# CoPE lookups: the table laid out with queries as rows, so that the numbers of one pick lie side by side

## The chip, the cores and the metric

The kernel runs on the 8 cores of one Trainium2 chip. Two cores share a batch of the input: each computes the layer for its batch and returns its half of the rows. The metric is the time of the slowest core in microseconds. Engines: TensorE (PE, with its weight loads as PEld), VectorE (DVE), ScalarE (ACT), GpSimd (POOL) and SyncE (SP), which issues most DMAs.

## The reference, cut to what matters

One decoder layer: self attention, cross attention with CoPE, a mixture of experts. The change touches only the cross attention:

```python
def cope(query, attn_logits, pos_emb):
    gates = jax.nn.sigmoid(attn_logits)
    pos = jnp.flip(jnp.cumsum(jnp.flip(gates, axis=-1), axis=-1), axis=-1)
    pos = jnp.minimum(pos, npos_max - 1)
    pos_ceil, pos_floor = jnp.ceil(pos).astype(jnp.int32), jnp.floor(pos).astype(jnp.int32)
    logits_int = jnp.einsum('bhqd,dn->bhqn', query, pos_emb)
    logits_ceil = jnp.take_along_axis(logits_int, pos_ceil, axis=-1)
    logits_floor = jnp.take_along_axis(logits_int, pos_floor, axis=-1)
    w = pos - pos_floor
    return logits_ceil * w + logits_floor * (1.0 - w)
logits = jnp.einsum('bhqd,bhkd->bhqk', Q, K) / sqrt(d)
scores = jax.nn.softmax(logits + cope(Q, logits, pos_emb), axis=-1)
out = jnp.einsum('bhqk,bhkd->bhqd', scores, V)
```

On each core there are 16 heads, 1,024 queries and 1,024 keys, 32 numbers a head, 64 positions.

## The kernel before

`build_cope_attention` takes two thirds of the time. It works through 32 quads (a head and half of its queries, `QUAD` = 512 queries); a quad has 4 tiles of 128 queries, 128 tiles in all, each against all 1,024 keys in blocks of 128.

The lookup is done without a gather. For every query and every key block, the interpolated value is a piecewise linear function of the position. Its coefficients (14 numbers, `WIDTH`, out of 16 kept) depend on the query and on an anchor, one of 16 places on the axis of positions. `tables` (L1108) makes them for a whole quad: a matmul of the `knots` (16 numbers `m` times 16 anchors `a`) with the queries, in two parts n of 128 rows each, in fp32r. ACT copies each part out of PSUM (`keep_table`, L1271, 128 x 512 numbers). SP stores them in DRAM (`send_tables`, L1029) and reads them back (`load_table`, L1038) in eight DMAs, one for each `l`: the 128 partitions of `table` are 8 values of `l`, the query's place in a group of eight, times 16 anchors. Rows of other `l` are zero (memset once). The tile is `[128, 8 l, 14 m, 64]`; the last dimension counts the groups of eight queries (16 a tile).

For each (query, key block), the anchor is known as a digit. The digits go through DRAM too (L1043) and come back spread over the partitions (`load_hot`, L1054); DVE compares them with each partition's own digit and gets `hot`, a one-hot matrix (`compare`, L1418). `pick` (L1152) then selects: for each of the 16 groups `h` of a tile, one fp32 matmul with `hot[:, h, :]` (128 x 128) as weights and the 112 table numbers of that group (8 `l` x 14 `m`) as the moving operand. It writes 112 columns of `pick_ps` for the rows (key block, place in the group), `m` outer in steps of 32 numbers and `l` inner in runs of 8. After 12 of the 16 picks PE turns the peak of an earlier tile (L1195).

The order of a tile n is written out by hand:

- PE, step n: `turn_anchor` (t = 3), `shift(n-2)`, `tables(i+2)` (t = 2 and 3), `gates(i+1)` (t = 0 and 1), `values(n-3)`, `logits(n-1)`, `places(i+1)` (t = 2, L1128), `add_start(n-1)`, `add_middle(n-1)`, `add_rest(n-1)` (L1188), `pick(n+1)`.
- DVE, step n: `mux(n)` (L1427) when the picks of n are done, the products of tile n, `compare` and `merge` and `near` by t, `top(n-1)` (L1466), `top_row(n-1)` (L1472) when the peak is turned, `recip(n-3)`. `pick(n+1)` may start when the products of n are all but done, since `pick_ps` is there once.
- POOL: the sums of the products (L1549, seven a tile), and between them `link` (L1529, three in each of t = 1 and 2) and `spread` (L1539). `places` waits for the last link.
- SP, step of quad i: digits for tile 2, queries of quad i+2, keys, digits for tile 3, then the digits of quad i+1 out and in, `send_tables(i+2)`, `load_table(i+2)`, values `load_v` (L1023), and in the next step again the digits for tile 2. The digits of a quad's tile 2 thus stand directly behind a table load and a `c_v` load.

A table loaded in quad i is first read in quad i+2.

Of the kernel before, what the change touches and what calls it, by code (L numbers as in the profile page):

```python
# [16 lines left out]
U8 = mybir.dt.uint8  # L17
ALU = mybir.AluOpType
ACT = mybir.ActivationFunctionType
# [19 lines left out]
QT = 128  # L39
QUAD = 4 * QT  # L40

WIDTH = 14
# [865 lines left out]
def build_cope_attention(nc, q_parts, k_parts, v_heads, pos_emb, digit_rows, table_rows, reach, ident_dram):  # L908
# [7 lines left out]
    with ExitStack() as ctx:  # L916
        sb, ps, sem, sems = allocators(nc, ctx)
# [3 lines left out]
        ones = sb("c_ones", [128, 128])  # L921
        emb, slopes, bends = (sb(f"c_{n}", [128, 80]) for n in ("emb", "slopes", "bends"))
        knots_whole, knots = sb("c_knotswhole", [128, 16, 16]), sb("c_knots", [128, 16, 16], F32R)
        digit_row, digit = sb("c_digitrow", [1, 128]), sb("c_digit", [128, 1])
        thresholds = sb("c_thresholds", [128, len(BENDS)])
        q = [sb(f"c_q{r}", [128, QUAD], F32R) for r in range(3)]
        k = [sb(f"c_k{r}", [128, SEQ], F32R) for r in range(2)]
# [5 lines left out]
        anchor_rows = sb("c_anchorrows", [128, QUAD], U8)  # L933
        digits = [sb(f"c_digits{x}", [128, 16, 128], U8) for x in range(2)]
        table_sb = [sb(f"c_tablesb{n}", [128, QUAD]) for n in range(2)]
        table = [sb(f"c_table{s}", [128, 8, WIDTH, 64]) for s in range(2)]
        hot = [sb(f"c_hot{x}", [128, 16, 128]) for x in range(2)]
        total = [sb(f"c_total{x}", [128, 8, QT]) for x in range(2)]
        start_at = [sb(f"c_start{x}", [128, 2, QT], F32R) for x in range(2)]
# [6 lines left out]
        pick_ps = ps("c_pickps", [128, 4, 16, 32])  # L946
        score_ps = ps("c_scoreps", [128, 8, QT])
        gate_ps = ps("c_gateps", [128, QUAD])
# [7 lines left out]
        s_tablerows, s_tableload, s_digitrows = (sem(f"c_s{n}") for n in ("tablerows", "tableload", "digitrows"))  # L956
# [44 lines left out]
        @block.sync  # L1001
        def _(sp):

            def load_q(i):

                after(sp, s_logit, 4 * i - 8)
                rows = slice(i // 2 * D_HEAD, (i // 2 + 1) * D_HEAD)
                for part in range(2):
                    q_rows = q_parts[part, rows, (i % 2) * QUAD:(i % 2 + 1) * QUAD].unsqueeze(0).to_broadcast([2, D_HEAD, QUAD])
                    sp.dma_start(q[i % 3][part * 64:(part + 1) * 64, :].bitcast(F32), q_rows).then_inc(s_q[i % 3], 16)  # L1010

            def load_k(head):

                after(sp, s_logit, 8 * head - 8)
                rows = slice(head * D_HEAD, (head + 1) * D_HEAD)
                for turn in range(2):
                    sp.dma_start(k[head % 2][turn * 64:(turn + 1) * 64, :].bitcast(F32), k_parts[:, rows, :]).then_inc(s_k[head % 2], 16)

            def load_v(i, s):

                head = i // 2
                after(sp, s_pv, 4 * i - 4)
                sp.dma_start(v[s][:, :, 0:D_HEAD], v_heads[bass.ds(head, 1)].rearrange("a p c d -> (a p) c d")).then_inc(s_v[s], 16)  # L1023

            def send_tables(i, s):

                for n in range(2):
                    sp.wait_ge(s_tablesb, 2 * i + n + 1)
                    sp.dma_start(table_rows[s, n * 128:(n + 1) * 128, :], table_sb[n][:, :]).then_inc(s_tablerows, 16)  # L1029

            def load_table(i, s):

                after(sp, s_pickps, 4 * i - 4)
                sp.sem_inc(s_tablefree, 1)
                sp.wait_ge(s_tablerows, 32 * (i + 1))
                src = table_rows[s].rearrange("(m a) (l x) -> l a m x", a=16, l=8)
                for l in range(8):
                    sp.dma_start(table[s][l * 16:(l + 1) * 16, l, :, :], src[l, :, 0:WIDTH, :]).then_inc(s_tableload, 16)  # L1038

            def send_digits(i, s):  # L1040

                sp.wait_ge(s_anchorsb, i + 1)
                sp.dma_start(digit_rows[s].rearrange("t p j -> p t j"), anchor_rows[:, :].rearrange("p (t j) -> p t j", t=4))\  # L1043
                    .then_inc(s_digitrows, 16)

            def load_hot(i, s, t):

                x = t % 2
                after(sp, s_hot, 4 * i + t - 1)
                if t == 0:  # L1050
                    sp.sem_inc(s_hotfree, 1)
                    sp.wait_ge(s_digitrows, 16 * (i + 1))
                src = digit_rows[s, t].rearrange("(l h) j -> l (h j)", l=8).unsqueeze(1).to_broadcast([8, 16, 2048])
                sp.dma_start(digits[x][:, :, :], src).then_inc(s_hotload[x], 16)  # L1054

            def step(i, s):
                load_hot(i, s, 2)
                if i + 2 < QUADS:
                    load_q(i + 2)
                if s == 0 and i + 2 < QUADS:  # L1060
                    load_k(i // 2 + 1)
                load_hot(i, s, 3)
                if i + 1 < QUADS:
                    send_digits(i + 1, 1 - s)
                    load_hot(i + 1, 1 - s, 0)
                    load_hot(i + 1, 1 - s, 1)
                if i + 2 < QUADS:
                    send_tables(i + 2, s)
                    load_table(i + 2, s)
                if i + 1 < QUADS:  # L1070
                    load_v(i + 1, 1 - s)

            sp.dma_start(ident[:, :], ident_dram).then_inc(s_const, 16)
            sp.dma_start(emb[:, 8:8 + NPOS], pos_emb.unsqueeze(0).to_broadcast([4, D_HEAD, NPOS])).then_inc(s_const, 16)
            load_q(0)
            load_k(0)
            load_q(1)
            sp.wait_ge(s_blank, 4)
            load_v(0, 0)
            send_tables(0, 0)  # L1080
            send_digits(0, 0)
            load_hot(0, 0, 0)
            load_hot(0, 0, 1)
            load_table(0, 0)
            send_tables(1, 1)
            load_table(1, 1)
            for i in range(QUADS):
                step(i, i % 2)

        @block.tensor  # L1090
        def _(pe):
# [8 lines left out]
            def tables(i, n):  # L1100

                if n == 0:
                    pe.wait_ge(s_q[i % 3], 32 * (i // 3 + 1))
                    after(pe, s_gate, 8 * i)
                else:
                    pe.wait_ge(s_tablesb, 2 * i + 1)
                    after(pe, s_anchorsb, i)
                nc.tensor.matmul(gate_ps[:, :], knots[:, 8 * n:8 * n + 8, :].rearrange("p m a -> p (m a)"), q[i % 3][:, :],  # L1108
                                 start=True, stop=True).then_inc(s_tableps, 1)

            def gates(i, n):

# [26 lines left out]
            def pick(n, between):  # L1139

                i, s, t, x = where(n)
                pe.wait_ge(s_hot, n + 1)
                if t == 0:
                    pe.wait_ge(s_tableload, 128 * (i + 1))
                after(pe, s_prod, PRODUCTS * n - 1)
                for h in range(16):
                    if h == 12:
                        between()
                    if h == 8:
                        after(pe, s_prod, PRODUCTS * n)  # L1150
                    r = h % 4
                    mm = nc.tensor.matmul(pick_ps[:, h // 4, 0:WIDTH, r * 8:(r + 1) * 8], hot[t % 2][:, h, :],  # L1152
                                          table[s][:, :, :, t * 16 + h].rearrange("p l m -> p m l"), start=True, stop=True)
                mm.then_inc(s_pickps, 1)

            def logits(n):
# [107 lines left out]
        def _(act):  # L1264
            act.wait_ge(s_init, 6)

            def keep_table(i, n):

                act.wait_ge(s_tableps, 2 * i + n + 1)
                after(act, s_tablerows, 32 * i)  # L1270
                nc.scalar.activation(table_sb[n][:, :].rearrange("p (l x) -> p l x", l=8), gate_ps[:, :].rearrange("p (x l) -> p l x", l=8),  # L1271
                                     ACT.Copy).then_inc(s_tablesb, 1)

            def gate(i, s, n):

# [79 lines left out]
        def _(dve):  # L1355
            nc.vector.memset(ones[:, :], 1.0).then_inc(s_init, 1)
            nc.vector.memset(knots_whole[:, :, :], 0.0).then_inc(s_init, 1)
            for k, (_, _, _, knot, _, _) in enumerate(BENDS):
                ins = nc.vector.memset(thresholds[:, k:k + 1], knot)
# [11 lines left out]
            dve.wait_ge(s_edge, 3)  # L1371
            for m in range(2):
                at = 10 + 2 * m
                nc.vector.tensor_tensor(knots_whole[:, 2 * m, :], emb[:, at:at + 61:4], bends[:, at - 1:at + 60:4], ALU.subtract)
                nc.vector.tensor_scalar(knots_whole[:, 2 * m + 1, :], slopes[:, at - 2:at + 59:4], 0.5, None, ALU.mult)
            for k in range(10):
                ins = nc.vector.tensor_scalar(knots_whole[:, 4 + k, :], bends[:, 5 + k:5 + k + 61:4], 0.5, None, ALU.mult)
            ins.then_inc(s_edge, 1)
            dve.wait_ge(s_edge, 4)
            nc.vector.tensor_copy(knots[:, :, :], knots_whole[:, :, :]).then_inc(s_edge, 1)  # L1380
# [589 lines left out]
def build_decoder_layer(nc, a):  # L1970

    def scratch(name, shape, dt=F32):
        return nc.dram_tensor(name, shape, dt).ap()
# [5 lines left out]
    z_t, z_sums = scratch("t_zt", [B, D, SEQ]), scratch("t_zsums", [B, 128, D])  # L1979
    x_rows, out_rows, ident = a["x"].rearrange("b s d -> (b s) d"), a["out"].rearrange("b s d -> (b s) d"), a["ident"]  # L1980

    digit_rows, table_rows = scratch("t_digits", [2, 4, 128, 128], U8), scratch("t_tables", [2, 256, QUAD])

    def cross_place(i, s, t):
        head = i // 2
# [68 lines left out]
```

## Time and profile before

| | us |
|---|---|
| median of 3 runs | 2843.08 (2840.35 to 2922.37) |
| the profiled execution | 2862.27 |
| its span, slowest core (6) | 2860.6 |
| spans of the 8 cores | 2824.6 to 2860.6 |

The page of the profiled execution begins:

```profile
span 2860.6 us, 35544 instructions; the slowest of 8 cores (2824.6 to 2860.6 us)
PE 2595.5 (91%) x12080; PEld 1950.0 (68%) x12080; DVE 1803.0 (63%) x3146; ACT 1207.4 (42%) x2046; POOL 1510.1 (53%) x1323
...
PE   8794999987649999999999999999999999999944
PEld 3572555544438888888888888888888888888721
DVE  1234454533337777777777777777777777777634
ACT  0141333331144555555555555544555455545310
POOL 0002333310047677767767777776777777776422
PEclk8786999998869999999999999999999999999966
DMA  7332111113221121112111121111211112111041
```

The second line gives each engine's busy time, its share of the span and its instructions. Below it are 40 slices of the span, each digit a busy share in tenths; PEclk is the clock that TensorE was granted, in tenths of full speed. The even stretch from the 12th slice to the 38th is the CoPE attention.

### The profile page before, as it was taken

What the parts mean: (1) busy time and instruction counts of PE and PEld (TensorE: products, weight loads), DVE (VectorE), ACT (ScalarE), POOL (GpSimd) and SP (SyncE); (2) the same over time, 40 slices, a digit from 0 to 9 for tenths busy, and PEclk for the clock granted to TensorE, in tenths of its full rate; (3) what the DMA queues carried; (4) which work ended last, traced back from release to release, by engine and by line L of the source; (5) the groups of instructions that cost most, each with busy time, mean ns of one, the idle gap of its engine ahead of it and who ended that gap; (6) DMA issues with size and microseconds to landing.
All of it is one profiled execution on the core that took longest, in us unless ns stands there. A gap on an engine that the chain in (4) does not pass through costs nothing. (4 is left out here: it accounts for less than half of the span.)

```text
span 2860.6 us, 35544 instructions; the slowest of 8 cores (2824.6 to 2860.6 us)
## 1 busy us (share of the span) xinstructions
PE 2595.5 (91%) x12080; PEld 1950.0 (68%) x12080; DVE 1803.0 (63%) x3146; ACT 1207.4 (42%) x2046; POOL 1510.1 (53%) x1323
## 2 busy tenths in 40 slices
PE   8794999987649999999999999999999999999944
PEld 3572555544438888888888888888888888888721
DVE  1234454533337777777777777777777777777634
ACT  0141333331144555555555555544555455545310
POOL 0002333310047677767767777776777777776422
PEclk8786999998869999999999999999999999999966
DMA  7332111113221121112111121111211112111041
GB/s 174 81 85 86 57 55 56 56 26 118 69 62 37 48 61 51 44 37 61 50 49 44 37 64 51 45 44 44 64 48 40 44 54 60 45 37 38 15 132 63
DMA packets 278658, 166.97 MB, mean 58 GB/s; under 512 B 212930, under 2 KB 225986, under 8 KB 278478
## 3 DMA queue, kind: packets, MB, share of 16 engines
q1 hardware_dynamic: 260046, 162.60, 20.2%
q10 hardware_dynamic: 18432, 2.11, 0.5%
q8 instruction: 96, 1.57, 0.2%
q14 instruction: 84, 0.69, 0.1%
HBM read 117.14 MB, written 47.45 MB: 58 GB/s over the span
## 5 line engine op out<-in xcount | busy, mean ns | idle before, releaser
L1549 POOL TENSOR_TENSOR c_total<-c_total,c_over 128x384 f32<-128x384 f32 (+3 forms) x896 | 833.4, 930 | 480.3 <-DVE c_over L1452 368.7
L1152 PE MATMUL c_pickps<-c_table,c_hot 128*128 128x112 f32 x4096 | 827.8, 370 | 29.1 <-DVE c_hot L1418 17.1
L1152 PEld LDWEIGHTS c_pickps<-c_table,c_hot 128*128 128x128 f32 x4096 | 777.5, 207 | 106.6 <-DVE c_hot L1418 52.1
L1300 ACT ACTIVATE c_over<-c_place,c_thresholds 128x384 f32<-128x384 f32 (+4 forms) x1024 | 550.7, 606 | 199.5 <-PE c_scoreps L1179 198.5
L1452 DVE TENSOR_TENSOR c_over<-c_over,c_pickps 128x384 f32<-128x384 f32 (+3 forms) x896 | 341.1, 449 | 0.0
L1427 DVE COPY_PREDICATED c_pickps<-c_upper,c_pickps 128x256 f32<-128x256 uint32 (+1 forms) x256 | 199.8, 826 | 174.8 <-PE c_pickps L1152 174.8
L1539 POOL TENSOR_TENSOR c_place<-c_place 128x1024 f32<-128x1024 f32 (+1 forms) x128 | 267.2, 2109 | 64.2 <-DVE c_place L1412 64.2
L1529 POOL TENSOR_TENSOR c_place<-c_place 128x512 f32<-128x512 f32 x192 | 244.6, 1274 | 49.8 <-ACT c_place L1283 31.2
L1214 PEld LDWEIGHTS c_softps<-c_v,c_probs 128*128 128x128 f32 x2048 | 250.8, 193 | 12.2 <-issue 1.1
L694 POOL CAST a_q<-a_q 128x1024 fp32r<-128x1024 f32 x15 | 15.6, 1043 | 455.8 <-DMA a_k<-t_ka 455.8
L676 ACT ACTIVATE a_probs<-a_turnedps 128x1024 f32<-128x1024 f32 x128 | 131.0, 1024 | 281.6 <-PE a_turnedps L570 281.6
L1214 PE MATMUL c_softps<-c_v,c_probs 128*128 128x33 f32 x2048 | 241.8, 273 | 0.7 <-ACT c_o L1315 0.7
L1179 PE MATMUL c_scoreps<-c_over,c_ident 128*128 128x512 f32 x512 | 240.3, 591 | 0.0
L621 DVE TENSOR_REDUCE a_max<-a_peakps 128x1 f32<-128x1024 f32 x128 | 153.6, 1222 | 117.0 <-PE a_peakps L557 116.4
L1472 DVE TENSOR_REDUCE c_rowmax<-c_softps 128x1 fp32r<-128x128 f32 x128 | 37.3, 292 | 252.2 <-PE c_softps L1195 252.2
L1188 PE MATMUL c_scoreps<-c_total,c_ident 128*128 128x512 f32 x384 | 185.5, 592 | 0.0
L1308 ACT ACTIVATE c_probs<-c_scoreps 128x1024 f32<-128x1024 f32 x128 | 130.8, 1022 | 129.2 <-PE c_scoreps L1201 129.2
L1418 DVE TENSOR_SCALAR c_hot<-c_digits,c_digit 128x2048 f32<-128x2048 uint8 x128 | 175.5, 1371 | 13.6 <-DMA c_digits<-t_digits 13.1
L1315 ACT ACTIVATE c_o<-c_softps,c_rden 128x32 f32<-128x32 f32 x128 | 36.8, 287 | 348.1 <-DVE c_rden L1478 348.1
L1277 ACT ACTIVATE c_place<-c_gateps 128x512 f32<-128x512 f32 x256 | 151.7, 593 | 70.6 <-PE c_gateps L1119 70.6
L1450 DVE TENSOR_TENSOR c_over<-c_over,c_pickps 128x512 f32<-128x512 f32 x256 | 163.2, 677 | 0.0
L1466 DVE TENSOR_REDUCE c_peak<-c_scoreps 128x128 f32<-128x1024 f32 x128 | 155.5, 1215 | 7.2 <-PE c_scoreps L1188 0.7
(213 smaller groups left out, 3550.6 us busy)
## 6 DMA issues: line engine op xcount, KB each, us to landing
c_digits<-t_digits SPq DMA_DIRECT2D x128, 256.0 KB
t_tables<-c_tablesb SPq DMA_DIRECT2D x64, 256.0 KB, 3.9
c_table<-t_tables SPq DMA_DIRECT2D x256, 56.0 KB, 2.3
a_q<-t_qa SPq DMA_DIRECT2D x16, 512.0 KB
a_k<-t_ka SPq DMA_DIRECT2D x16, 512.0 KB
c_q<-t_qb SPq DMA_DIRECT2D x64, 128.0 KB
c_k<-t_kb SPq DMA_DIRECT2D x32, 256.0 KB
t_kb<-m_out SPq DMA_DIRECT2D x16, 256.0 KB, 3.5
```

Source lines behind the costliest of these rows:

```text
L1152: mm = nc.tensor.matmul(pick_ps[:, h // 4, 0:WIDTH, r * 8:(r + 1) * 8], hot[t % 2][:, h, :], table[s][:, :, :, t * 16 + h].rearrange("p l ...
L1179: mm = nc.tensor.matmul(score_ps[:, 4 * half:4 * half + 4, :], ident[:, :], over[x][:, 16 + 4 * half:20 + 4 * half, :], start=False, stop= ...
L1188: mm = nc.tensor.matmul(score_ps[:, 4 * half:4 * half + 4, :], ident[:, :], total[x][:, 4 * half:4 * half + 4, :], start=False, stop=True)
L1214: mm = nc.tensor.matmul(soft_ps[:, 256:256 + D_HEAD + 1], probs[x][:, key, :], v[s][:, key, :], start=(key == 0), stop=(key == 7))
L1300: nc.scalar.activation(over[x][:, at:at + keys, :], place[s][:, key:key + keys, t * QT:(t + 1) * QT], ACT.Relu, scale=sign, bias=threshold ...
L1418: nc.vector.tensor_scalar(hot[x][:, :, :], digits[x][:, :, :], digit[:, :], None, ALU.is_equal).then_inc(s_hot, 1)
L1427: ins = nc.vector.copy_predicated(pick_ps[:, :, at:at + width, :], far.unsqueeze(2).to_broadcast([128, 4, width, 32]), pick_ps[:, :, at + ...
L1450: nc.vector.tensor_tensor(part, part, picked(col, keys)[:, :, blocks, :], ALU.mult).then_inc(s_prod, 1)
L1452: nc.vector.tensor_tensor(a, a, picked(col, keys), ALU.mult).then_inc(s_prod, 1)
L1529: nc.gpsimd.tensor_tensor(place[s][:, slot, :], place[s][:, slot, :], place[s][:, prev, :], ALU.add).then_inc(s_chain, 1)
L1539: nc.gpsimd.tensor_tensor(a, place[s][:, 4:5, cols].to_broadcast([128, keys, 256]), a, op).then_inc(s_placed, 1)
L1549: nc.gpsimd.tensor_tensor(a, a, b, ALU.add).then_inc(s_add, 1)
```

## The change

The table gets queries as rows. `tables` turns the matmul round: the queries of one tile are the weights, the knots (now stored anchor outer, number inner) the moving operand of 256 columns, two matmuls for each part instead of one of 512 columns. A table row in DRAM is then one query with its 256 numbers, 14 numbers of one anchor side by side. `table` in SBUF becomes `[128, 64, 8 l, 14 m]`: the 112 numbers of a pick are contiguous. The eight DMAs of `load_table` write runs of 14 numbers (56 bytes) where they wrote runs of 64 (256 bytes). `pick` reads its operand contiguously, `l` outer and `m` inner, and so writes PSUM in that order: after every number a step of 32. The copy of ACT is in order. The setup writes `knots_whole` through a view with the other strides.

```diff
+        whole_of = knots_whole[:, :, :].rearrange("p a m -> p m a")
...
-        table = [sb(f"c_table{s}", [128, 8, WIDTH, 64]) for s in range(2)]
+        table = [sb(f"c_table{s}", [128, 64, 8, WIDTH]) for s in range(2)]
...
-                    sp.dma_start(table_rows[s, n * 128:(n + 1) * 128, :], table_sb[n][:, :]).then_inc(s_tablerows, 16)
+                    sp.dma_start(table_rows[s, 2 * n:2 * n + 2].rearrange("t q am -> q t am"), table_sb[n][:, :].rearrange("q (t am) -> q t am", t=2))\
+                        .then_inc(s_tablerows, 16)
...
-                src = table_rows[s].rearrange("(m a) (l x) -> l a m x", a=16, l=8)
+                src = table_rows[s].rearrange("t (h l) (a m) -> l a (t h) m", l=8, a=16)
                 for l in range(8):
-                    sp.dma_start(table[s][l * 16:(l + 1) * 16, l, :, :], src[l, :, 0:WIDTH, :]).then_inc(s_tableload, 16)
+                    sp.dma_start(table[s][l * 16:(l + 1) * 16, :, l, :], src[l, :, :, 0:WIDTH]).then_inc(s_tableload, 16)
...
-                nc.tensor.matmul(gate_ps[:, :], knots[:, 8 * n:8 * n + 8, :].rearrange("p m a -> p (m a)"), q[i % 3][:, :],
-                                 start=True, stop=True).then_inc(s_tableps, 1)
+                for t in range(2):
+                    mm = nc.tensor.matmul(gate_ps[:, t * 256:(t + 1) * 256], q[i % 3][:, (2 * n + t) * QT:(2 * n + t + 1) * QT],
+                                          knots[:, :, :].rearrange("p a m -> p (a m)"), start=True, stop=True)
+                mm.then_inc(s_tableps, 1)
...
-                    mm = nc.tensor.matmul(pick_ps[:, h // 4, 0:WIDTH, r * 8:(r + 1) * 8], hot[t % 2][:, h, :],
-                                          table[s][:, :, :, t * 16 + h].rearrange("p l m -> p m l"), start=True, stop=True)
+                    mm = nc.tensor.matmul(pick_ps[:, h // 4, 0:WIDTH, r * 8:(r + 1) * 8].rearrange("p m l -> p l m"), hot[t % 2][:, h, :],
+                                          table[s][:, t * 16 + h, :, :], start=True, stop=True)
...
-                nc.scalar.activation(table_sb[n][:, :].rearrange("p (l x) -> p l x", l=8), gate_ps[:, :].rearrange("p (x l) -> p l x", l=8),
-                                     ACT.Copy).then_inc(s_tablesb, 1)
+                nc.scalar.activation(table_sb[n][:, :], gate_ps[:, :], ACT.Copy).then_inc(s_tablesb, 1)
...
-    digit_rows, table_rows = scratch("t_digits", [2, 4, 128, 128], U8), scratch("t_tables", [2, 256, QUAD])
+    digit_rows, table_rows = scratch("t_digits", [2, 4, 128, 128], U8), scratch("t_tables", [2, 4, 128, 256])
```

## Rows read from the trace of the kernel before

**Rows 1.** Busy times of a stretch; after the engines clock, DMA share, GB/s.

```profile
1500.00:1700.00 200.00, 198.13 (x1003) 163.57 (x1002) 153.34 (x275) 105.75 (x180) 142.83 (x132) 0.99 0.15 45
```

**Rows 2.** Timeline of PE: start us, duration us, line, what, shapes, idle before.

```profile
829.20 6.98 PE L1152 MATMUL c_pickps<-c_table,c_hot 128*128 128x112 f32 x32 [8.79 <-DMA c_table<-t_tables]
...
1503.44 4.77 PE L1152 MATMUL c_pickps<-c_table,c_hot 128*128 128x112 f32 x24
...
1513.01 1.07 PE L1128 MATMUL c_gateps<-c_place,c_before 128*128 128x512 f32 x2
...
1517.43 1.88 PE L1188 MATMUL c_scoreps<-c_total,c_ident 128*128 128x512 f32 x4
1519.14 4.79 PE L1152 MATMUL c_pickps<-c_table,c_hot 128*128 128x112 f32 x24
...
1541.24 1.87 PE L1214 MATMUL c_softps<-c_v,c_probs 128*128 128x33 f32 x16
1542.94 1.09 PE L1161 MATMUL c_scoreps<-c_q,c_k 128*128 128x128 f32 x8
1543.87 0.45 PE L1119 MATMUL c_gateps<-c_q,c_k 128*128 128x512 f32 x1
...
1548.14 4.79 PE L1152 MATMUL c_pickps<-c_table,c_hot 128*128 128x112 f32 x24
1552.75 0.29 PE L1195 MATMUL c_softps<-c_ident,c_peak 128*128 128x128 f32 x1
...
1562.02 4.77 PE L1152 MATMUL c_pickps<-c_table,c_hot 128*128 128x112 f32 x24
```

**Rows 3.** Busy times of the first picks, columns as in rows 1.

```profile
829.00:834.00 5.00, 4.80 (x22) 4.83 (x23) 0.00 (x0) 0.00 (x0) 0.00 (x0) 0.50 0.29 72
```

**Rows 4.** Groups by line: busy us, mean ns of one, idle before and releaser.

```profile
L1466 DVE TENSOR_REDUCE c_peak<-c_scoreps 128x128 f32<-128x1024 f32 x128 | 155.5, 1215 | 7.2 <-PE c_scoreps L1188 0.7
L621 DVE TENSOR_REDUCE a_max<-a_peakps 128x1 f32<-128x1024 f32 x128 | 153.6, 1222 | 117.0 <-PE a_peakps L557 116.4
...
L1271 ACT ACTIVATE c_tablesb<-c_gateps 128x512 f32<-128x512 f32 x64 | 38.1, 595 | 158.2 <-PE c_gateps L1108 158.2
...
L1289 ACT ACTIVATE c_anchorrows<-c_gateps 128x512 uint8<-128x512 f32 x32 | 19.1, 597 | 54.6 <-PE c_gateps L1136 54.6
```

**Rows 5.** Timeline of SP, columns as in rows 2 (time is that of issuing).

```profile
1594.54 3.77 SPq L1038 DMA_DIRECT2D c_table<-t_tables  x8
1598.35 0.57 SPq L1023 DMA_DIRECT2D c_v<-t_vb  x1
1598.96 0.59 SPq L1054 DMA_DIRECT2D c_digits<-t_digits  x1
```

**Rows 6.** DMA queues from 1600 to 1601.5 us: packets, MB, share of 16 engines.

```profile
q1 hardware_dynamic: 1062, 0.17, 70.1%
```

**Rows 7.** DMA queue and one DMA issue (KB, us to landing) of the page.

```profile
q1 hardware_dynamic: 260046, 162.60, 20.2%
...
t_tables<-c_tablesb SPq DMA_DIRECT2D x64, 256.0 KB, 3.9
```

**Rows 8.** Instructions on c_digits, 1500 to 1617 us: min/median/max ns, first, last start.

```profile
L1418 DVE TENSOR_SCALAR c_hot<-c_digits,c_digit x8: 1277/1286/1485, 1505.1 to 1608.4; 128x2048 f32<-128x2048 uint8 x8
```

**Rows 9.** Timeline of DVE, columns as in rows 2.

```profile
1540.85 1.56 DVE L1427 COPY_PREDICATED c_pickps<-c_upper,c_pickps 128x256 f32<-128x256 uint32 x2 [1.28 <-PE c_pickps L1152]
...
1553.08 0.29 DVE L1472 TENSOR_REDUCE c_rowmax<-c_softps 128x1 fp32r<-128x128 f32 x1 [1.98 <-PE c_softps L1195]
...
1554.72 1.56 DVE L1427 COPY_PREDICATED c_pickps<-c_upper,c_pickps 128x256 f32<-128x256 uint32 x2 [1.28 <-PE c_pickps L1152]
```

**Rows 10.** Timeline of POOL, columns as in rows 2.

```profile
1514.02 6.61 POOL L1549 TENSOR_TENSOR c_total<-c_total,c_over 128x512 f32<-128x512 f32 x7 [2.08 <-DVE c_over L1452]
...
1544.87 7.42 POOL L1549 TENSOR_TENSOR c_total<-c_total,c_over 128x512 f32<-128x512 f32 x7 [2.91 <-DVE c_over L1452]
...
1558.74 3.31 POOL L1549 TENSOR_TENSOR c_total<-c_total,c_over 128x512 f32<-128x512 f32 x3 [2.40 <-DVE c_over L1452]
```

More of the change, by code:

```diff
@@ L1373, in _ @@
                 at = 10 + 2 * m
-                nc.vector.tensor_tensor(knots_whole[:, 2 * m, :], emb[:, at:at + 61:4], bends[:, at - 1:at + 60:4], ALU.subtract)
-                nc.vector.tensor_scalar(knots_whole[:, 2 * m + 1, :], slopes[:, at - 2:at + 59:4], 0.5, None, ALU.mult)
+                nc.vector.tensor_tensor(whole_of[:, 2 * m, :], emb[:, at:at + 61:4], bends[:, at - 1:at + 60:4], ALU.subtract)
+                nc.vector.tensor_scalar(whole_of[:, 2 * m + 1, :], slopes[:, at - 2:at + 59:4], 0.5, None, ALU.mult)
             for k in range(10):
-                ins = nc.vector.tensor_scalar(knots_whole[:, 4 + k, :], bends[:, 5 + k:5 + k + 61:4], 0.5, None, ALU.mult)
+                ins = nc.vector.tensor_scalar(whole_of[:, 4 + k, :], bends[:, 5 + k:5 + k + 61:4], 0.5, None, ALU.mult)
             ins.then_inc(s_edge, 1)
```

## The prediction, made before the changed kernel was timed

> **What bounds the kernel now.** I read the page first: its slices show one long even stage, the CoPE attention, for two thirds of the 2,860.6 us. The busy times of a stretch inside it show TensorE (PE) at 99%, VectorE (DVE) at 77%, GpSimd (POOL) at 71%, the DMA engines at 15%, at a granted clock of 0.99 [rows 1]. A busy PE may still be a waiting one, so I looked at PE's timeline for what lies between two groups of picks. The picks of one tile start at 1503.44, those of the tile four later at 1562.02: a quad of four tiles takes 58.58 us, and PE shows next to no gap in it [rows 2]. PE sets the pace, so a nanosecond off a PE instruction counts here until another engine takes over.
>
> A pick matmul is fp32 and is recorded twice. Twelve picks, 24 records, run from 1548.14 to 1552.75: 0.192 us a record of 112 columns [rows 2]. Its neighbours are faster for more work: eight records of 128 columns from 1542.94 to 1543.87 are 0.116 us each, 16 of 33 columns from 1541.24 to 1542.94 are 0.106 each, and four of 512 columns (fp32, L1188, 1517.43 to 1519.14) are 0.43 each, 0.84 ns a column [rows 2]. At that rate 112 columns stream in 0.094 us. So the pick spends 0.098 us on something that is neither columns nor the weight load. The start of the stage says that it is not the array: 32 records from 829.20 take 6.98 us with the tail of the last, at most 0.218 each, most of them at a granted clock of 0.50, the lower level, against 0.192 at the upper one [rows 2, 3]. A cost set by the array's clock would halve. What is left is the memory at either end: the reads, where every one of the 112 numbers lies alone (256 or 3,584 bytes from the next), or the writes to PSUM, in runs of 8 with 14 jumps.
>
> **The change, part by part.**
> Picks, reads: the 112 numbers of a pick become contiguous, as in all the fast neighbours. I take 0.111 us a record, the middle of the 0.106 and 0.116 above. 32 records a tile × 0.081 = 2.6 us a tile, 10.4 us a quad.
>
> Picks, writes: PSUM is now written with a jump of 128 bytes after every number instead of after eight. No row shows a matmul that writes so. From below it costs nothing. From above: if the 14 jumps of today cause the whole 0.098, a jump costs 7 ns and 112 cost 0.78 us a record. The nearest rows are other accesses to PSUM with jumps: ACT copies 512 numbers out of PSUM in steps of 8 in 595 ns (L1271) and in order in 597 (L1289); DVE reduces 1,024 numbers with a step of 128 in 1,215 ns and contiguous in 1,222 [rows 4]. Jumps in PSUM are free there at about 1 ns a number, and a pass of the pick would write one in 0.84 ns. I take zero.
>
> Against this stands a rule of the Trainium skill (Advanced Engine Details and Errata, PSUM Cachelines): PSUM lines hold two fp32 values, and a non-contiguous pattern significantly slows a matmul. Today's writes come in runs of eight, so this trace neither shows nor excludes it. [...]
>
> Tables: `tables` issues two matmuls of 256 columns for one of 512. Their columns are the same and two records at the 0.11 floor fit in the 0.22 us of one; I take 0, and if one weight load shows, 64 × 0.11 = 7 us. The ACT copy keeps its 595 ns [rows 4]. The stores go from 128 to 256 packets, 0.15 us more at the rate below, once per store, on a wait that PE does not see. The edge copies in the setup are the same instructions with other strides, a few hundred ns once.
>
> Table load: SP issues the same eight DMAs, but their runs go from 1,792 of 256 bytes to 8 × 16 × 64 = 8,192 of 56 bytes a quad. Today they take about 4 us, paced by issuing (eight in 3.77 us) [rows 5]. No row has a 56-byte run. Nearest is `c_v`, 1,024 runs of 128 bytes: in the 1.5 us in which it moves, 1,062 packets pass with the 16 engines 70.1% busy, 708 a us, or 1,010 were they all busy [rows 6]. So X, the transfer of one table, is 8192/1010 = 8.1 us, or 11.6 us at 708 a us; from below, eight issues of 0.57 us (that of the `c_v` DMA) are 4.6; from above, the page's mean packet (260,046 packets in 20.2% of 16 spans = 35.6 ns) × 512 packets an engine = 18.2 us [rows 5, 7]. I take 8.1.
>
> Who waits for it? The table itself is read a quad later, no matter. But behind it on SP's queue stand `c_v` and the digits for the tile after next (L1054), whose compare stalls DVE. Now: first table DMA at 1594.54, digits issued at 1598.96, and their compare at 1608.4, 13.9 us after the first [rows 5, 8]. The digits are 256 KB; a store of that size lands 3.9 us after its issue [rows 7], so I let them land at 1602.9, 8.3 after the first table DMA. Of this 3.8 is X of today; the rest stays, so digits arrive at X + 4.5. One pick group lies between, 2.6 us shorter afterwards, so the compare is due at 11.3 and the slack is 6.8 − X: a stall of 1.3 us, less about 0.5 that DVE can absorb (next part). I book 0.8 us a quad.
>
> DVE: what a faster pick triggers. From the start of the mux (1540.85) DVE works without a gap to 1551.10, and waits for `turn_peak` [rows 9]. The picks start 7.29 us after the mux and the next mux comes 6.58 after that (1548.14, 1554.72). Afterwards the whole is 7.29 + 6.58 − 2.6 = 11.3 us, `turn_peak` is at 7.29 + 24 × 0.111 = 10.0, and DVE, free at 10.25, is done with rowmax and reciprocal at 10.7. It idles 0.6 us instead of over 3: near the bound, not over it. The pick's own wait on the products keeps its distance, as both ends count from the mux.
>
> POOL: its gaps now are 2.91 us before the sums of one tile, 2.40 before the next and 2.08 before the third [rows 10]. In between it works 11.5 us (sums and links, 1544.87 to 2.40 before 1558.74), and a tile will last 11.3. `places` on PE (1513.01) needs the links; they end 1.08 us ahead of it (2.08 before 1514.02, so 1511.94) [rows 2, 10]. Two shorter tiles move PE up by 5.2 us, POOL by only its 2.40 gap: the links are late by 5.2 − 2.4 − 1.1 = 1.7 us, once a quad.
>
> Sum: 58.6 − 10.4 + 0.8 + 1.7 = 50.7 us a quad, 7.9 less, over 31 quads (the first one runs in part at the low clock) −245 us. At the start the first pick waits 8.79 us for its table [rows 2], 4 us longer, and the next digits stand behind two tables: +8. Together −237 on the profiled execution's 2862.3 us: 2625. That execution is 19 us above the median of 2843.1, so 2606; I say 2605.
>
> **The rivals.**
> (a) The writes take over. If each write to a line of its own costs what each read does now, a record stays at 0.192 us, a quad at 58.6, and the longer table fits (X = 8.1 against a slack of 9.4): 2843 + 8, about 2850, no change. This is the skill's rule above as a mechanism. For it: the same 112 lonely numbers are now on the write side, and matmuls accumulate there in two passes. Against: [rows 4], and the write has 0.84 ns per number. Chance 0.15; that part of the gain goes, 2740 to 2786, another 0.06.
> (b) The jumps were the limit all along: each of 112 costs 7 ns, a record 0.88 us, 22 us more a tile, the kernel about twice as long. Any price between 0.098 and that is slower too. Chance 0.07.
> (c) On the other side by the transfers: the table holds up the digits. Place: the wait of L1418 for `c_digits` in the first tile of each quad. At the mean packet's 35.6 ns X is 18.2, the stall 18.2 − 6.8 − 0.5 = 10.9 us, a quad 48.2 + 1.7 + 10.9 = 60.8: +2.2 × 31 + 8, about 2919. It decides from X = 16 us, 31 ns a packet and engine, where the stall eats the 8.7 us left of the gain. For it: 4.6 times as many packets, in the shortest runs; against: the 128-byte rows are at half of that. Chance 0.08.
> (d) DVE or POOL gives back more than I book, as both will be over 80% busy; this widens my case upward, it makes no case of its own.
>
> **How the numbers follow.** My case has 0.64. Its own range: with no stall on POOL or digits and all of 10.4 a quad 2843 − 322 + 8 = 2529; with X = 11.6 (stall 4.3) and 7 us for the table matmuls a quad of 54.2 gives 2843 − 136 + 15 = 2722; with 20 us more for (d), 2740. The whole range takes in (a): 2530 to 2865, holding 0.85. Faster by over 2% (below 2786; 2% is about what a measurement can tell): 0.64 + 0.06 = 0.70. Same: 0.15. Slower: 0.07 + 0.08 = 0.15.
>
> **What would show it.** Reads right, writes free: a pick record at 0.11 us, 24 of them in 2.7 us instead of 4.61. (a): 4.61 stays. (b): well above. Digits: `DVE c_hot <- DMA c_digits` about once a quad, 1 us each; (c): 10 us each. POOL: `PE c_gateps L1128 <- POOL c_place`, 1.7 us a quad. DVE's wait for `turn_peak` (1.98 us in that tile) shrinks to under 0.5 us. The share of the DMA engines rises from 15% to about 25. I would be wrong most simply if the 0.098 us is not the reads.

## The result: no gain, 0.7% slower

The changed kernel takes 2864.8 us (median of 4 executions, 2860.8 to 2930.2) against 2843.3 before: 1.007 times as long, with a 95% interval of 1.005 to 1.010. That is no change by the 2% measure, but beyond its noise a small loss, where 2605 was forecast. Some executions of any of these kernels, the 2930.2 among them, fall into a slower state with a lower granted clock; the ratios, and the times of the experiments below, leave them out, and the changed kernel takes 2862 us without them.

The first lines of the page after and its slices:

```profile
span 2865.9 us, 35672 instructions; the slowest of 8 cores (2802.4 to 2865.9 us)
PE 2440.4 (85%) x12144; PEld 1771.8 (62%) x12144; DVE 1828.5 (64%) x3146; ACT 1210.2 (42%) x2046; POOL 1476.0 (52%) x1323
...
PEclk9888999989679898999888998889988899889976
DMA  7432111113122232223222232222322223211041
...
q1 hardware_dynamic: 473038, 162.60, 25.6%
```

PE is busy for 155 us less than before and the span is not shorter. The granted clock shows eights in the long stage, where there were nines. The DMA queue moves the same bytes in 473,038 packets instead of 260,046 [rows 7], and is busy for 25.6% of the span instead of 20.2%.

The picks did what they should. Groups by line, after:

```profile
L1156 PE MATMUL c_pickps<-c_table,c_hot 128*128 128x112 f32 x4096 | 496.9, 277 | 41.2 <-DVE c_hot L1421 21.8 <-DMA c_table<-t_tables 16.1 <-DVE c_over L1453 3.2
```

PE's timeline after, over three tiles (start us, duration us, line, what, idle before), shows where it went:

```profile
1523.25 2.93 PE L1156 MATMUL c_pickps<-c_table,c_hot 128*128 128x112 f32 x24 [0.42 <-DVE c_hot L1421]
...
1534.64 2.83 PE L1156 MATMUL c_pickps<-c_table,c_hot 128*128 128x112 f32 x24
1537.31 0.27 PE L1199 MATMUL c_softps<-c_ident,c_peak 128*128 128x128 f32 x1
1537.41 1.04 PE L1156 MATMUL c_pickps<-c_table,c_hot 128*128 128x112 f32 x8
1543.21 1.22 PE L1205 MATMUL c_scoreps<-c_negident,c_rowmax 128*128 128x512 f32 x2 [4.75 <-DVE c_rowmax L1475]
1544.23 0.63 PE L1123 MATMUL c_gateps<-c_q,c_k 128*128 128x512 f32 x1
1544.66 3.46 PE L1218 MATMUL c_softps<-c_v,c_probs 128*128 128x33 f32 x16
1547.92 1.95 PE L1165 MATMUL c_scoreps<-c_q,c_k 128*128 128x128 f32 x8
...
1555.24 2.83 PE L1156 MATMUL c_pickps<-c_table,c_hot 128*128 128x112 f32 x24
...
1573.65 2.60 PE L1156 MATMUL c_pickps<-c_table,c_hot 128*128 128x112 f32 x22
```

24 records run from 1534.64 to 1537.31, 0.111 us each, where it was 0.192 [rows 2]. The first tile takes 11.4 us (1523.25 to 1534.64), the second 20.6, the third 18.4. In the second PE stands for 4.75 us, and what follows runs at half speed: the 16 records of `values` need 3.26 us (1544.66 to 1547.92) instead of 1.70 [rows 2]. The busy times of the two stretches, columns as in rows 1, show the granted clock go from 1.00 to 0.50:

```profile
1534.00:1542.00 8.00, 4.46 (x35) 3.82 (x33) 3.60 (x4) 3.51 (x3) 7.02 (x8) 1.00 0.62 78
1543.00:1552.00 9.00, 8.79 (x33) 8.02 (x34) 7.18 (x16) 4.47 (x9) 4.28 (x5) 0.50 0.20 72
```

Averaged over the quads, the distances of the picks are 11.4, 20.2, 15.6 and 12.6 us, 59.8 a quad, against 58.7 before. Left to the picks alone they would be 11.4, 11.3, 13.1 and 12.5: those of before less 2.6 each.

DVE is what PE waits for, and DVE waits for digits. Its waits for them from 1000 to 2600 us (total us, times, longest), before and after:

```profile
DVE c_hot L1418 <- DMA c_digits<-t_digits: 4.7, 10, 0.9
DVE c_hot L1421 <- DMA c_digits<-t_digits: 147.5, 47, 6.9
```

DVE's timeline after:

```profile
1535.15 1.23 DVE L1469 TENSOR_REDUCE c_peak<-c_scoreps 128x128 f32<-128x1024 f32 x1
1540.67 2.29 DVE L1421 TENSOR_SCALAR c_hot<-c_digits,c_digit 128x2048 f32<-128x2048 uint8 x1 [4.30 <-DMA c_digits<-t_digits]
1542.88 0.28 DVE L1475 TENSOR_REDUCE c_rowmax<-c_softps 128x1 fp32r<-128x128 f32 x1
...
1558.57 1.96 DVE L1421 TENSOR_SCALAR c_hot<-c_digits,c_digit 128x2048 f32<-128x2048 uint8 x1 [1.91 <-DMA c_digits<-t_digits]
```

SP's timeline after, the DMAs behind it:

```profile
1524.48 9.17 SPq L1040 DMA_DIRECT2D c_table<-t_tables  x8
1533.69 2.14 SPq L1024 DMA_DIRECT2D c_v<-t_vb  x1
1535.88 0.86 SPq L1056 DMA_DIRECT2D c_digits<-t_digits  x1
1536.78 1.08 SPq L1011 DMA_DIRECT2D c_q<-t_qb  x2
1537.91 1.75 SPq L1018 DMA_DIRECT2D c_k<-t_kb  x2
1539.70 2.66 SPq L1056 DMA_DIRECT2D c_digits<-t_digits  x1
```

The eight table DMAs need 9.17 us to be issued, 1.15 each, against 3.77 [rows 5]; the digits of tile 2 go out 11.4 us after the first of them instead of 4.4. Those of tile 3 stand behind everything, the keys too.

### The profile page after: what moved, and what is told of

Read it like the earlier page. It is cut to its first block and busy times, and to the rows that moved or that the text cites. A ratio compares the mean times of both kernels' runs of the same rounds, so it can differ in the third digit from the quotient of the medians.

```text
span 2865.9 us, 35672 instructions; the slowest of 8 cores (2802.4 to 2865.9 us)
## 1 busy us (share of the span) xinstructions
PE 2440.4 (85%) x12144; PEld 1771.8 (62%) x12144; DVE 1828.5 (64%) x3146; ACT 1210.2 (42%) x2046; POOL 1476.0 (52%) x1323
## 3 DMA queue, kind: packets, MB, share of 16 engines
q1 hardware_dynamic: 473038, 162.60, 25.6%
## 5 line engine op out<-in xcount | busy, mean ns | idle before, releaser
L1552 POOL TENSOR_TENSOR c_total<-c_total,c_over 128x384 f32<-128x384 f32 (+3 forms) x896 | 775.6, 866 | 350.3 <-DVE c_over L1455 238.7
L1156 PEld LDWEIGHTS c_pickps<-c_table,c_hot 128*128 128x128 f32 x4096 | 489.3, 193 | 113.8 <-issue 66.3
L1156 PE MATMUL c_pickps<-c_table,c_hot 128*128 128x112 f32 x4096 | 496.9, 277 | 41.2 <-DVE c_hot L1421 21.8
L1532 POOL TENSOR_TENSOR c_place<-c_place 128x512 f32<-128x512 f32 x192 | 266.2, 1386 | 187.9 <-ACT c_place L1286 169.3
L1218 PEld LDWEIGHTS c_softps<-c_v,c_probs 128*128 128x128 f32 x2048 | 303.4, 229 | 12.1 <-issue 1.4
L1218 PE MATMUL c_softps<-c_v,c_probs 128*128 128x33 f32 x2048 | 294.1, 304 | 0.7 <-ACT c_o L1318 0.7
L676 ACT ACTIVATE a_probs<-a_turnedps 128x1024 f32<-128x1024 f32 x128 | 131.1, 1024 | 284.9 <-PE a_turnedps L570 284.9
L694 POOL CAST a_q<-a_q 128x1024 fp32r<-128x1024 f32 x15 | 15.6, 1041 | 430.6 <-DMA a_k<-t_ka 430.6
L1205 PE MATMUL c_scoreps<-c_negident,c_rowmax 128*128 128x512 f32 x256 | 103.1, 488 | 155.6 <-DVE c_rowmax L1475 155.6
L1175 PE MATMUL c_scoreps<-c_start,c_identr 128*128 128x512 f32 x512 | 186.8, 495 | 0.0
L1165 PE MATMUL c_scoreps<-c_q,c_k 128*128 128x128 f32 x1024 | 175.9, 326 | 0.7 <-ACT c_probs L1311 0.7
L1123 PE MATMUL c_gateps<-c_q,c_k 128*128 128x512 f32 x256 | 152.5, 596 | 17.1 <-ACT c_place L1280 9.0
```

What stands on the lines that cost most here:

```text
L1175: nc.tensor.matmul(score_ps[:, 4 * half:4 * half + 4, :], ident_r[:, :], start_at[x][:, part, :].unsqueeze(1).to_broadcast([128, 4, QT]), ...
L1218: mm = nc.tensor.matmul(soft_ps[:, 256:256 + D_HEAD + 1], probs[x][:, key, :], v[s][:, key, :], start=(key == 0), stop=(key == 7))
L1532: nc.gpsimd.tensor_tensor(place[s][:, slot, :], place[s][:, slot, :], place[s][:, prev, :], ALU.add).then_inc(s_chain, 1)
L1552: nc.gpsimd.tensor_tensor(a, a, b, ALU.add).then_inc(s_add, 1)
```

## The experiments

Theory A, formed from the traces above: the picks' gain is real, and each quad gives it back where a compare waits for digits queued behind the table, and in the low clock after it. Theory B: the gain went into the transfers as such, or into DVE and POOL, and would go anyway.

**One transfer moved.**

```diff
-                load_hot(i, s, 2)            # head of the step, behind table and values
...
                     load_hot(i + 1, 1 - s, 1)
+                    load_hot(i + 1, 1 - s, 2)   # ahead of send_tables, load_table
```

> The changed kernel with one transfer moved: the digits of the next quad's tile 2 are issued ahead of the table load on SP's queue, nothing else. Theory A (the quick picks are real, and a quad loses them again to the digits that stand behind 11 us of table transfer): the second tile of a quad, now about 20 us, falls to 11.3, a quad to 11.4 + 11.3 + 13.3 + 12.4 = 48.4 and at most 51 if the digits of tile 3 are late instead; 2600 to 2690 us in all. Theory B (the time went into the transfer as such, into queues and memory that every engine shares, or into a POOL and a DVE that have no room): the wait only changes its name and the time stays within 2% of 2864.

Measured 2855 us, a ratio of 1.004 (1.002 to 1.006) to the kernel before: no gain, against the forecast of theory A. The second tile is mended and the third pays. The first 24 records of each of three tiles' picks (those of the other 8 are left out):

```profile
1546.31 2.83 PE L1157 MATMUL c_pickps<-c_table,c_hot 128*128 128x112 f32 x24
1557.58 2.83 PE L1157 MATMUL c_pickps<-c_table,c_hot 128*128 128x112 f32 x24
1587.52 2.83 PE L1157 MATMUL c_pickps<-c_table,c_hot 128*128 128x112 f32 x24
```

The second tile takes 11.3 us (1546.31 to 1557.58), as forecast; the third 29.9. Over the stage the third takes 29.8 in quads in which keys are loaded and 18.7 in the others. The keys come over two of the 16 engines: in the changed kernel from 1546 to 1555 us, with little else under way,

```profile
q1 hardware_dynamic: 106, 0.43, 12.1%
```

an eighth of the engines is busy (packets, MB, share). The Trainium skill says why (DMA: Bandwidth & Descriptors, Why a DMA increments its semaphore by 16 and not by 1): a DMA runs on the largest number of engines, up to 16, that divides the slowest dimension of both its access patterns, and the keys' source has 2 there. The trace agrees: 12.1% of 16 engines is 1.9. So theory A as I had put it, one late transfer, fell: the wait belongs to whatever digits come last in the queue.

**Seven of eight table DMAs left out** (`range(8)` in `load_table` becomes `range(1)`, so most of the table stays zero).

> The changed kernel with one of the eight table DMAs (1,024 runs of 56 bytes instead of 8,192); the other seven eighths of the table stay zero, so most lookups give zero, which leaves the instructions as they are. Theory A: with the queue short the digits are in time in their old place, a quad takes 48 to 50 us, 2570 to 2640 in all, about the same as with the digits moved ahead. Theory B with POOL or DVE as the bound: no more than 2% better than 2864.

Measured 2684 us, 0.946 (0.938 to 0.955). Over 2% better, so B with POOL or DVE as the bound is out; but 44 us above the forecast's upper end. Waits from 1000 to 2600 us (total, times, longest), this kernel:

```profile
DVE c_hot L1421 <- DMA c_digits<-t_digits: 43.7, 22, 4.1
...
PE c_gateps L1132 <- POOL c_place L1532: 20.2, 15, 1.6
```

With no table in the way the digits are still late in the quads with keys: quick picks alone had used up that slack too.

**Slow reads, and old writes.** The 2 × 2 of reads and writes. First: the pick reads 112 numbers 256 bytes apart (others than the change reads), and writes as in the change; each line is cut to the operand that differs.

```diff
-  table[s][:, t * 16 + h, :, :]
+  table[s][:, :, :, :].rearrange("p x l m -> p (x l m)")[:, t * 16 + h::64].rearrange("p (l m) -> p l m", l=8)
```

> The changed kernel with all its transfers and its writes, but each pick reads 112 numbers that lie 256 bytes apart in the table (other numbers than the right ones). If the reads set the pick's pace before, a record takes 0.19 us again (24 records in 4.6 us) although the writes are those of the change; if the order of the writes mattered it stays at 0.11 or goes above 0.19. With slow picks the digits have 9.4 us of slack against a transfer of 11 to 12: theory A says a wait of 2 to 3 us in one tile of a quad, of which DVE absorbs most, so 2850 to 2930 us, near the kernel before. If the transfers themselves slowed the engines it would be above 2950.

Second: contiguous reads, PSUM in the old runs of 8 (so numbers land in other places).

```diff
-  pick_ps[:, h // 4, 0:WIDTH, r * 8:(r + 1) * 8].rearrange("p m l -> p l m")
...
-  table[s][:, t * 16 + h, :, :]
+  pick_ps[:, h // 4, 0:WIDTH, r * 8:(r + 1) * 8]
...
+  table[s][:, t * 16 + h, :, :].rearrange("p l m -> p (l m)").rearrange("p (m l) -> p m l", l=8)
```

> The changed kernel, reading contiguously, but writing PSUM in the old order (14 runs of 8 numbers); the numbers land in other places than the right ones. If a jump after every number costs nothing beside one after eight, a record stays at 0.111 us and the time within 1% of 2864; if the writes cost anything it gets faster.

Groups by line, the first and then the second kernel:

```profile
L1156 PE MATMUL c_pickps<-c_table,c_hot 128*128 128x112 f32 x4096 | 830.0, 371 | 45.2 <-DVE c_hot L1422 25.6 <-DMA c_table<-t_tables 16.4 <-DVE c_over L1454 3.1
```

```profile
L1156 PE MATMUL c_pickps<-c_table,c_hot 128*128 128x112 f32 x4096 | 499.1, 277 | 39.7 <-DVE c_hot L1422 19.1
```

Reads decide (371 ns of one record with its tail, or 277), writes do nothing: 277 with either order. In time: 2944 us, 1.035 (1.033 to 1.038), for the slow reads, and 2869 for the old writes, in a single execution. The first is above the forecast, whose upper end was 2930; with slow picks too, digits are late (104.2 us of such waits from 1000 to 2600 us).

**All digits first.** The changed kernel with its transfers in another order, which in a step is now: queries, keys, digits out, digits of tiles 0 and 1, tables out, digits of tiles 2 and 3, table in, values.

> The changed kernel with the digits of tile 2 and of tile 3 both issued ahead of the table load (digits of all four tiles, then table, values, queries, keys). With tile 2 alone moved, the wait went over to the digits of tile 3, which stand behind table, values, queries and keys. Theory A now (all that the picks gave was lost to digits behind other transfers, and to the lower clock that PE falls to in the gap): no wait for digits is left but that of the quad's first tiles, a quad takes 48.4 plus 1 to 3 us for the links of POOL, 2600 to 2650 us in all. Theory B (the transfers or the other engines hold it): not under 2690, the time with seven eighths of the table transfer left out.

> The kernel with all digits first once more, for its interval against the kernel before: 2630 to 2660, a ratio of 0.925 to 0.935.

2633 us the first time, 2635 the second, which has the interval 0.927 (0.923 to 0.930). Its waits, stretch as above:

```profile
PE c_gateps L1136 <- POOL c_place L1536: 37.1, 28, 1.6
DVE c_hot L1425 <- DMA c_digits<-t_digits: 11.9, 16, 1.8
```

The waits for digits fall from 147.5 us to 11.9 though the table transfers are all there. What is left is the links of POOL: in its PE timeline

```profile
1525.97 1.09 PE L1169 MATMUL c_scoreps<-c_q,c_k 128*128 128x128 f32 x8
1528.34 2.04 PE L1136 MATMUL c_gateps<-c_place,c_before 128*128 128x512 f32 x2 [1.27 <-POOL c_place L1536]
```

and its busy times around it (granted clock before the last two columns)

```profile
1525.00:1528.00 3.00, 2.06 (x19) 1.92 (x18) 2.93 (x6) 0.74 (x2) 2.71 (x3) 1.00 0.00 0
1528.00:1531.40 3.40, 3.06 (x5) 1.50 (x5) 2.98 (x8) 0.00 (x0) 3.11 (x4) 0.50 0.00 0
```

a wait of 1.27 us and 3.4 us at the lower clock behind it.

**And `places` one step later**, on top of the order above.

```diff
-                    if t == 2 and at == 0 and more:
+                    if t == 2 and at == 1 and more:
                         places(i + 1, 1 - s, 2 * i + 5 if most else None)
```

> The kernel with all digits first, and PE's two matmuls of `places` put one step later (after add_start), so that they don't stand and wait for POOL's links. If the 1.3 us wait with the lower clock behind it costs 2 to 3 us a quad, this gives 40 to 100 us more, 2540 to 2600; if the rest of that tile is DVE's own work, nothing.

Measured 2563 us, 0.899 (0.891 to 0.907), the fastest of all these kernels. The distances of the picks in one quad:

```profile
1509.68 2.83 PE L1160 MATMUL c_pickps<-c_table,c_hot 128*128 128x112 f32 x24
...
1522.09 2.93 PE L1160 MATMUL c_pickps<-c_table,c_hot 128*128 128x112 f32 x24 [0.42 <-DVE c_hot L1425]
...
1533.45 2.83 PE L1160 MATMUL c_pickps<-c_table,c_hot 128*128 128x112 f32 x24
...
1544.72 2.83 PE L1160 MATMUL c_pickps<-c_table,c_hot 128*128 128x112 f32 x24
```

12.4, 11.4 and 11.3 us; the tile with `places`, which follows, takes 13.7 on average, where it took 16.3 with `places` in its old spot. A wait of 1.3 us with its low clock was worth 2.7 us a quad (52.2 to 49.5 on average). Busy times of the stretch of rows 1, this kernel:

```profile
1500.00:1700.00 200.00, 196.21 (x1232) 155.83 (x1230) 184.86 (x328) 126.29 (x214) 171.19 (x157) 1.00 0.30 58
```

DVE is now at 92% and POOL at 86%, PE at 98%: three engines near the bound, and a granted clock of 1.00.

**The clock alone.** Five matmuls whose results nobody uses fill PE's gap in the second tile of the changed kernel.

> The changed kernel as it is, with 4.3 us of matmuls into the idle gate bank at the start of each quad's second tile, where PE otherwise idles 4.75 us for the digits and the granted clock goes to its lower level for 7 to 14 us. They do no work for the result. If the clock makes a part of the loss, the second tile falls from 20.1 to 15 or 16 us and the time from 2864 to 2710 to 2780; if the wait alone makes it, the time stays at 2850 or above.

Measured 2833 us, 0.995 (0.991 to 0.998), so 1.3% less than the changed kernel's 1.007. That lies between the two forecasts. The clock has a part, but about a quarter of what I had expected. A likely reason, argued and not shown here: PE gets to the third tile sooner and waits there for digits that come no sooner, as it did when one transfer was moved.

**Controls for the order.** First the kernel before with all digits first; then slow reads with the new transfers and all digits first.

> The kernel before the change with the same order of transfers as the kernel with all digits first. Before the change no digits were late and PE set the pace, so the order is worth nothing there: within 1% of 2843.

> Slow picks (112 numbers 256 bytes apart, other numbers than the right ones) with the transfers of the change, all digits issued ahead of the table. It is the fourth corner of picks slow or quick, digits behind or ahead: slow and behind took 2944, quick and behind 2864, quick and ahead 2653. If the new transfers cost time only through their place in the queue, this one is within 1% of the kernel before, 2820 to 2870. If 8,192 short runs also slow the engines or the memory, it stays above 2880.

The order is worth nothing before the change: 1.000 (0.996 to 1.004). Slow reads with digits first take 2855 and 2869 us in two executions, 1% above before at the most; with the digits behind it was 2944. Its waits for digits, from 1000 to 2600 us, are 8.6 us where there were 104.2:

```profile
DVE c_hot L1426 <- DMA c_digits<-t_digits: 8.6, 12, 1.8
```

So of the 100 us that the new transfers cost a slow kernel, 75 to 90 were their place in the queue. The four corners, in us: slow and behind 2944, slow and ahead 2855 to 2869, quick and behind 2862, quick and ahead 2633 to 2635. The gain of the picks is 82 behind and 220 to 236 ahead.

## Why the prediction was wrong, step by step

- Reads set the pick's pace, 0.111 us a record afterwards: right, and shown from both sides. The writes cost nothing: right. Rivals (a) and (b) are out. The measured 2864.8 lies just inside the whole range, whose upper end of 2865 was there for (a), writes as slow as the old reads; since (a) is out, that it reaches so far is luck, and "same" came true for a reason to which I gave no chance of its own.
- The quad of 48.2 us if nothing is late: nearly right. The kernel with digits first and `places` later still has a few short waits, and quads of 49.5.
- DVE: 11.3 us from mux to mux and 0.6 us idle. In that kernel DVE waits 0.62 us for the picks. Right.
- POOL: the links late by 1.7 us. In the changed kernel the digits hide this (PE waits 0.7 us for links in all of 1000 to 2600 us). With all digits first it is 1.27, once a quad: near in size, but I had not booked the low clock behind it, about 1.4 us more.
- **The step that failed: "I book 0.8 us a quad" for the digits.** It carried the result: the second tile takes 20.2 us instead of 11.3 and the third 15.6 instead of 13.1, 11.4 us a quad, and 48.2 + 11.4 is the 59.6 to 59.8 measured. Three things were wrong with it.
  - The size of X, the transfer of one table. I scaled `c_v`'s packet rate up to engines always busy, 8.1 us. On average they are not: from 1526 to 1536 us of the changed kernel 7,683 packets pass while the queue's share is 53.6%, though the engines fill for short stretches. The 8,192 runs of 56 bytes take 11.6 us in the quad shown and 11.0 on average. The rate as the rows had it, 708 a us, gave 11.6, my upper bound, and with it 4.3 us of stall; DVE's wait in that quad is 4.30.
  - The queue goes on. I followed the digits of tile 2 and never those of tile 3, which have table, values, queries and slow keys before them. They cost 2.5 us a quad on average: the third tile takes 17.9 in quads in which keys are loaded and 13.4 in the others.
  - A wait of PE is not paid once. The late compare itself takes 2.29 us instead of 1.29 [rows 8], for a reason that no run here isolates. And after 4.75 us of idling PE runs at the lower clock: from the end of its picks (1538.5) to the next (1555.2) it takes 16.8 us, of which 7.7 are the work of this stretch at the upper clock (a tile of 13.88 less 32 records of 0.192 [rows 2]), 4.75 the idling, and the other 4.3 the clock.
- Rival (c) had the place and the direction, and a chance of 0.08. I let it decide only from X = 16 because I priced the stall at its own length. With the other two items it decided at 11.
- The start: the first pick waits 16.1 us for its table (its line above) instead of 8.79, 7.3 more where I had 4.
- The share of the DMA engines in the stretch of rows 1 rises from 15% to 24%: about the 25 forecast.

## What to carry to other kernels

When a change shortens the engine that sets the pace and makes transfers longer, both eat the same slack: walk down the whole queue behind the longer transfer, to the last consumer, and order the queue by when things are needed, not by when they can be issued. Price a stall of TensorE at its length plus what follows at the lower clock. A moving operand whose 112 numbers each lie alone cost these fp32 matmuls a factor of 1.7 (0.192 us a record against 0.111); the same scatter on the PSUM side cost nothing.

## What the runs showed of the hardware that I had not expected

- An fp32 matmul that writes PSUM with a jump of 128 bytes after every number is as fast as with runs of eight (277 ns either way), and at 0.111 us a record it keeps the pace of its neighbours, 0.106 to 0.116 [rows 2]. The Trainium skill (Advanced Engine Details and Errata, PSUM Cachelines) has any non-contiguous pattern slow a matmul significantly; for this one, the measurement decides otherwise. A cost of the writes too small to show above that pace is not excluded.
- A DMA of 1,024 runs of 56 bytes, seven more behind it, takes 1.15 us to issue; the engines are about half busy meanwhile (53.6%).
- 1.27 us without work on PE were followed by 3.4 us at the lower clock. The kernel that avoided this wait was granted 1.00 in the stretch of rows 1, where the one that had it was granted 0.95.
